# A graph network on one core: the matmuls of the column-form products, split into two of 64 weight columns

## The chip, the core and the metric

The kernel runs on one NeuronCore of one Trainium2 chip. The metric is the device time of one execution in microseconds (us), smaller is better. Before the change the median of three runs is 149.67 us (149.14 to 149.72).

## What is computed

Two graph layers over N = 96 nodes with 1024 features each, all in float32. The first is attention over the nodes, with six 1024 x 1024 products ahead of it, a mask made from 3168 edges, and one output product; the second is a graph attention layer with one 1024 x 1024 matrix. Cut to what matters here:

```python
q = x @ wq.T + bq;  k = x @ wk.T + bk;  v = x @ wv.T + bv
q2 = (q @ wiq.T + biq).reshape(N, 16, 64).transpose(1, 0, 2)   # k2, v2 alike, with wik and wiv
scores = einsum('hnd,hmd->hnm', q2, k2) / 8 + mask
out = einsum('hnm,hmd->hnd', softmax(scores), v2)              # back to N x 1024
x = layernorm(x + out @ wo.T + bo)
h = x @ W                                                      # second layer: leaky-relu edge weights,
...                                                            # sums over neighbours, elu
return layernorm(x + elu(h_prime))
```

## The kernel before, in words

The seven weight matrices wq, wk, wiq, wik, wv, wiv, wo are streamed from HBM in this order, each in four tiles of 256 output features (TR = 256, TPM = 4), so 28 tiles of 1 MB, numbered 0 to 27. SyncE's and ScalarE's queues each issue half of a tile (`load`, L314; L297 and L304 are the DMA issues) into one of six `raw` buffers; the issue for tile n waits until tile n - 6 has been transposed. After tiles 14 to 17 a quarter of the second layer's matrix `gat_w` (1 MB each) is loaded as well (L312).

VectorE transposes every tile in blocks of 32 x 32 from `raw` into one of six `wt` buffers, in two halves j of 1024 elements (`transpose_tile`, L604, the instruction at L620), and signals `wt_ready` after each half. It does this for the tiles in order, in one loop (L744), with other work written between them: `compare_keys` after tiles 6 to 9, `read_edges` and `build_mask` after tile 15, `read_count` after 17, `mask_scores` (L668) after tiles 18 to 21, `invert_rowsums`, `divide_mix(0)` and `evacuate_oT(0)` after tile 25, ahead of the transposes of 26 and 27.

TensorE takes the tiles in order. Tiles 0 to 19 (wq, wk, wiq, wik, wv) are "column-form": `column_products` (L883) keeps the result transposed, features on the 128 partitions of PSUM and the 96 nodes along the free axis. Of each tile it makes two chunks j, each with eight matmuls over the chunks k of the contraction, the weight block of 128 x 128 stationary and `rhs` of 128 x 96 moving. It waits for `wt_ready` before each chunk (L890) and, from turn 2, for ScalarE's reading of the PSUM bank `acc` two tiles before (L888). ScalarE's `evacuate` (L473, L480) adds the bias and writes qT, kT, q2T, k2T or vT. Between the tiles stand other pieces of TensorE work: a transpose of the biases in the middle of tile 1 (L869), transposes of the edges after 2 (L874 to L879), `spread_keys` (L921) after 4 to 7, the edge products (L946, L949) after 12, a transpose (L955) after 14, the attention scores (L962) after tile 17.

Tiles 20 to 23 (wiv) are "row-form" (`row_products`, L901, L910): vT is stationary and 256 weight columns move; each waits for its whole tile. Between them stand transposes of the probabilities (L1008), the mixing of heads (L973), which needs ScalarE's copy of v2 (L521), and transposes of the mixed result (L981). Tiles 24 to 27 (wo) are used by `project` (L986, L996), which is of the same shape as `column_products` but not touched by the change. Behind it come the products of the second layer (L1041 to L1067), two layer norms and the output.

One matmul in float32 is two records of weight load and matmul in the trace: a column-form tile of 16 matmuls shows 32 records of each. They are called passes below. The lines touched are L896 to L898; nothing else is.

Of the kernel before, what the change touches and what calls it, by code (L numbers as in the profile page):

```python
# [30 lines left out]
def build(nc, x, src, dst, edge_type_5, etw, wq, bq, wk, bk, wv, bv, wiq, biq, wik, bik, wiv, biv, wo, bo,  # L31
# [4 lines left out]
    N, F = x.shape  # L36
    P = 128
    KC = F // P
# [11 lines left out]

    EXP0, EXP_STEP, MANTISSA = 78, 4, 23
    WARM_UP = (8, 4)
    POOL_TURNS = 14
    POOL_SIDES = [(k, side) for k in range(6) for side in range(2)] + [(6, 1), (7, 1)]
    NEG = -1.0e30
# [2 lines left out]
    TR = 256  # L58
# [22 lines left out]
    def matrix_of(tile):  # L81
        return tile - tile % TPM

    ctx = ExitStack()
    with ctx:
        def sb(name, shape, dt=f32):
            return ctx.enter_context(nc.sbuf_tensor(name, shape, dt))

        def ps(name):
            return ctx.enter_context(nc.psum_tensor(name, [P, 512], f32))  # L90
# [5 lines left out]
        wt = sb("wt", [P, NWT, KC * TR])  # L96
# [87 lines left out]
        acc = [ps(f"acc{i}") for i in range(2)]  # L184
# [260 lines left out]
        def _(act):  # L445
# [72 lines left out]
            def evacuate_v2(half):  # L518

                act.wait_ge(tile_done, T_WIV + 2 * half + 2)  # L520
                nc.scalar.activation(v2[:, half * HALF:(half + 1) * HALF], wide[half][0:N, :], ACT.Copy  # L521
                                     ).then_inc(wide_read, 1)
# [40 lines left out]
            evacuate_v2(1)  # L563
            add_up(range(9, POOL_TURNS))
            act.wait_ge(mean_psum, 1)
# [28 lines left out]
        def _(dve):  # L594
# [192 lines left out]
            residual_1(1)  # L787
            dve.wait_ge(wa_ready, POOL_TURNS)
            dve.wait_ge(wa_dve_ready, 2 * KC - POOL_TURNS)
            nc.vector.tensor_reduce(wa_sum[:, :], wa.rearrange("p k a -> p a k"), AX.X, ALU.add  # L790
# [62 lines left out]
        def _(pe):  # L853

            pe.wait_ge(ident_ready, 1)
            for _ in range(WARM_UP[0]):
                nc.tensor.matmul(misc[3][:, 0:P], ident[:, :], ident[:, :], start=True, stop=True)
            pe.wait_ge(x_band_ready, 1)
            for k in range(KC):
                last = nc.tensor.transpose(misc[k // 4][:, (k % 4) * N:(k % 4 + 1) * N],  # L860
                                           x_band[:, k * P:(k + 1) * P], ident[0:N, 0:N])
                if k % 4 == 3:
                    last.then_inc(xT_psum, 1)
            for _ in range(WARM_UP[1]):
                nc.tensor.matmul(misc[3][:, 0:P], ident[:, :], ident[:, :], start=True, stop=True)

            def transpose_biases():
                pe.wait_ge(bias_in, 16 * 7)
                nc.tensor.transpose(misc[2][:, 0:NB * KC], bias_rows[:, :], ident[0:NB * KC, 0:NB * KC]  # L869
                                    ).then_inc(bias_psum, 1)  # L870
# [12 lines left out]
            def column_products(tile, rhs):  # L883

                turn = tile
                m, slot = matrix_of(tile), tile % NWT
                if turn >= 2:
                    pe.wait_ge(acc_read, turn - 1)  # L888
                for j in range(2):
                    pe.wait_ge(wt_ready, 2 * tile + j + 1)  # L890
                    for k in range(KC):
                        if tile == 1 and j == 0 and k == KC // 2:
                            transpose_biases()
                        if tile == 0 and j == 0 and k % 4 == 0:
                            pe.wait_ge(xT_ready, k // 4 + 1)
                        last = nc.tensor.matmul(acc[turn % 2][:, j * N:(j + 1) * N],  # L896
                                                wt[:, slot, k * TR + j * P:k * TR + (j + 1) * P],
                                                rhs[:, k, :], start=(k == 0), stop=(k == KC - 1))  # L898
                last.then_inc(tile_done, 1)

            def row_products(tile, part):  # L901
# [24 lines left out]
            for tile in range(T_WIV):  # L926
# [15 lines left out]
                if tile == EDGES_AT:  # L942
# [5 lines left out]
                    for c in range(EC):  # L948
                        last = nc.tensor.matmul(wide[0][0:N, 0:2 * N], src_hot[:, c, :],  # L949
                                                dst_pair[:, c, :, :].rearrange("p s n -> p (s n)"), start=False,  # L950
                                                stop=(c == EC - 1))
# [4 lines left out]
                if tile == 17:  # L956
                    pe.wait_ge(acc_read, T_WV)
                    pe.wait_ge(keys_compared, len(KEY_GROUPS))
                    for b in BANK_ORDER:
                        for hh in HEADS_OF[b]:  # L960
                            rows = slice(HD * (hh % 2), HD * (hh % 2) + HD)
                            last = nc.tensor.matmul(misc[b][0:N, slot_of(hh) * N:(slot_of(hh) + 1) * N],  # L962
                                                    q2T[rows, hh // 2, :], k2T[rows, hh // 2, :],
                                                    start=True, stop=True)
# [108 lines left out]
            pe.wait_ge(yT_ready, 4)  # L1073
            pe.wait_ge(wa_ready, POOL_TURNS)
            pe.wait_ge(wa_dve_ready, 2 * KC - POOL_TURNS)
            graph_products(0, (0, 4, 1, 5))
            pe.wait_ge(yT_ready, 8)
            for k in range(KC):
                last = nc.tensor.transpose(wide[k // 4][0:N, (k % 4) * P:(k % 4 + 1) * P], yT[:, k, :],
                                           ident[:, :])  # L1080
                if k % 4 == 3:
# [7 lines left out]
                             start=True, stop=True).then_inc(spread_psum, 1)  # L1089
# [3 lines left out]
                             start=True, stop=True).then_inc(mean_psum, 1)  # L1093
# [13 lines left out]
                             start=True, stop=True).then_inc(agg_psum, 1)  # L1107
# [25 lines left out]
```

## Time and profile before

| | |
|---|---|
| median of three runs | 149.67 us |
| the profiled execution, its own time | 149.5 us |
| its span, first to last instruction | 147.7 us |
| TensorE matmul busy | 137.9 us (93%), 1110 passes |
| TensorE weight load busy | 127.7 us (86%) |
| VectorE busy | 104.6 us (71%) |
| GpSimd / ScalarE busy | 76.8 us (52%) / 54.0 us (37%) |
| mean granted TensorE clock | 0.992 of full speed |

All times in the rows below are in us from the start of the span, durations named "mean ns" are in nanoseconds. PE is TensorE's matmul side, PEld its weight loads, DVE is VectorE, ACT ScalarE, POOL GpSimd, SP SyncE; a q behind a name is that engine's instruction queue. Matmuls are pipelined: the mean duration of one (277 ns) is much longer than the distance from one to the next, which is found as the busy time of a group divided by its count.

### The profile page before, as it was taken

The page shows a single profiled execution, that of the slowest core. Times are in us where ns is not written, and L with a number is a line of the kernel's source. Part 1 is how long each engine was busy: PE and PEld are TensorE (multiplying, and loading weights), DVE is VectorE, ACT ScalarE, POOL GpSimd, SP SyncE. Part 2 cuts the span into 40 slices and gives each one's busy share as a digit, 9 for nine tenths or more (in the row PEclk, how much of TensorE's full clock was granted, in tenths as well). Part 3 has the DMA queues.
Part 4 walks back from the last instruction along what each step waited for, and adds up shares of the span by engine and source line. Part 5 has one row for each costly group of instructions (what it writes and reads, how often), then busy time and mean ns, then how long its engine had stood idle before and what let it go on. Part 6 is the DMA issues. An engine that isn't in the chain of part 4 may idle for free.

```text
span 147.7 us, 2937 instructions
## 1 busy us (share of the span) xinstructions
PE 137.9 (93%) x1110; PEld 127.7 (86%) x1110; DVE 104.6 (71%) x205; ACT 54.0 (37%) x158; POOL 76.8 (52%) x76
## 2 busy tenths in 40 slices
PE   5989998999999999999999999999999999999920
PEld 5879998889899999999999997778899898877820
DVE  0357566799999998874608999997899024854462
ACT  3202121077847111121111389995854300053210
POOL 6998898996003900000072337889999993100010
PEclk9999999999999999999999999999999999999996
DMA  5999999999999999999999999999100000000003
GB/s 115 272 292 316 339 350 346 345 348 347 348 347 350 344 346 345 348 347 346 346 349 347 342 345 345 349 314 289 56 2 0 0 4 0 0 0 0 4 0 107
DMA packets 36175, 34.66 MB, mean 235 GB/s; under 512 B 2984, under 2 KB 35952, under 8 KB 36160
## 3 DMA queue, kind: packets, MB, share of 16 engines
q1 hardware_dynamic: 17920, 17.37, 38.5%
q10 hardware_dynamic: 17696, 16.98, 37.8%
q0 software_dynamic: 544, 0.12, 0.5%
q8 instruction: 9, 0.15, 0.4%
q14 instruction: 6, 0.05, 0.1%
HBM read 34.06 MB, written 0.39 MB: 233 GB/s over the span
## 4 chain that ended last, share of the span: by engine, by line
PE 61%; issue 12%; DMA 12%; DVE 10%; ACTq 2%; ACT 1%; POOLq 0%; POOL 0%; DVEq 0%
PE acc L896 39%; DMA raw<-in_L_gnn_wk 9%; PE wide L910 8%; PE misc L996 5%; DVE wt L620 4%; DVE scratch L706 3%; DMA x_nodes<-in_x 3%; PE misc L962 1%; PE wide L949 1%; PE misc L921 1%; PE acc L1041 1%; ACTq L297 1%; ACTq L304 1%; PE acc L973 1%; PE misc L1008 1%
## 5 line engine op out<-in xcount | busy, mean ns | idle before, releaser
L620 DVE STREAM_TRANSPOSE wt<-raw 128x1024 f32<-128x1024 f32 x56 | 65.9, 1218 | 16.3 <-DMA raw<-in_L_gnn_wv 6.6
L430 POOL TENSOR_TENSOR wa_prod<-gat_w_sb,gat_a_all 128x1024 f32<-128x1024 f32 x14 | 32.2, 2326 | 32.7 <-DMA gat_w_sb<-in_L_gnn_W 23.0
L896 PEld LDWEIGHTS acc<-xT,wt 128*128 128x128 f32 x384 | 43.7, 192 | 3.2 <-issue 1.8
L896 PE MATMUL acc<-xT,wt 128*128 128x96 f32 x384 | 45.4, 277 | 1.1 <-DVE wt L620 1.1
L498 ACT ACTIVATE wa_prod<-wa_prod 128x1024 f32<-128x1024 f32 x14 | 14.8, 1054 | 9.2 <-POOL wa_prod L430 7.1
L996 PE MATMUL misc<-qT,wt 128*128 128x96 f32 x128 | 15.0, 276 | 0.3 <-DVE qT L723 0.3
L996 PEld LDWEIGHTS misc<-qT,wt 128*128 128x128 f32 x128 | 14.7, 192 | 0.5 <-DVE qT L723 0.5
L896 PE MATMUL acc<-kT,wt 128*128 128x96 f32 x128 | 14.7, 275 | 0.0
L896 PEld LDWEIGHTS acc<-kT,wt 128*128 128x128 f32 x128 | 14.5, 192 | 0.0
L896 PE MATMUL acc<-qT,wt 128*128 128x96 f32 x128 | 14.5, 276 | 0.0
L910 PE MATMUL wide<-wt,vT 128*96 128x256 f32 x64 | 14.5, 380 | 0.0
L896 PEld LDWEIGHTS acc<-qT,wt 128*128 128x128 f32 x128 | 14.4, 192 | 0.1
L910 PEld LDWEIGHTS wide<-wt,vT 128*96 128x96 f32 x64 | 10.1, 163 | 3.0
L442 POOL TENSOR_TENSOR small<-small 96x1 f32<-96x1 f32 x2 | 1.1, 564 | 19.4 <-DVE small L689 19.4
L504 ACT ACTIVATE apart<-node_ids,edge_cols 128x96 f32<-128x96 f32 x25 | 7.2, 362 | 9.7 <-issue 9.7
L631 DVE SCALAR_TENSOR_TENSOR scratch<-misc,edge_cols,later 128x128 f32<-128x128 f32 x25 | 6.9, 337 | 0.0
L733 DVE SCALAR_TENSOR_TENSOR vT<-misc,biasT,xT 128x96 f32<-128x96 f32 x8 | 2.0, 310 | 6.5 <-PE misc L996 6.5
L414 POOL TENSOR_SCALAR probs<-probs 128x2400 bf16<-128x2400 bf16 x1 | 6.3, 6297 | 0.1
L489 ACT ACTIVATE probs<-probs,small 96x96 f32<-96x96 f32 x16 | 5.8, 367 | 0.3 <-issue 0.3
L434 POOL TENSOR_TENSOR wsum<-wsum,gat_w_sb 128x384 f32<-128x384 f32 x6 | 5.6, 930 | 0.5
L1041 PE MATMUL acc<-gat_w_sb,vT 128*96 128x256 f32 (+1 forms) x32 | 5.8, 328 | 0.0
L480 ACT ACTIVATE k2T<-acc,biasT 128x96 f32<-128x96 f32 x8 | 2.3, 336 | 9.4 <-PE acc L896 9.4
(170 smaller groups left out, 163.4 us busy)
## 6 DMA issues: line engine op xcount, KB each, us to landing
raw<-in_L_gnn_wk SPq DMA_DIRECT2D x8, 256.0 KB, 13.0
raw<-in_L_gnn_wk ACTq DMA_DIRECT2D x8, 256.0 KB, 13.7
raw<-in_L_gnn_wiq SPq DMA_DIRECT2D x8, 256.0 KB, 11.4
raw<-in_L_gnn_wiq ACTq DMA_DIRECT2D x8, 256.0 KB, 12.5
raw<-in_L_gnn_wik SPq DMA_DIRECT2D x8, 256.0 KB, 11.0
raw<-in_L_gnn_wik ACTq DMA_DIRECT2D x8, 256.0 KB, 10.0
gat_w_sb<-in_L_gnn_W SPq DMA_DIRECT2D x8, 256.0 KB, 11.6
gat_w_sb<-in_L_gnn_W ACTq DMA_DIRECT2D x8, 256.0 KB, 12.6
```

What stands on the lines that cost most here:

```text
L414: nc.gpsimd.tensor_scalar(src_hot, src_hot, 0.0, None, ALU.is_equal).then_inc(src_hot_ready, 1)
L430: nc.gpsimd.tensor_tensor(wa_prod[:, turn % 2, :], w_cols[:, k, :], gat_a_all[:, side, :], ALU.mult).then_inc(wa_prod_ready, 1)
L434: ins = nc.gpsimd.tensor_tensor(wsum[:, :], wsum[:, :], w_cols[:, k, 0:3 * P], ALU.add)
L489: nc.scalar.activation(probs[:, hh, :], probs[:, hh, :], ACT.Exp, bias=col(NMAX + 4 * b + slot_of(hh)), accum_out=col(ROWSUM + place_of(hh ...
L498: nc.scalar.activation(wa_prod[:, turn % 2, :], wa_prod[:, turn % 2, :], ACT.Copy, accum_out=wa[:, k, side:side + 1]).then_inc(wa_ready, 1)
L504: last = nc.scalar.activation(apart[:, j, :], node_ids[:, :], ACT.Square, scale=-1.0, bias=edge_cols[:, 1, DG * g + j:DG * g + j + 1])
L620: nc.vector.transpose(o, i).then_inc(wt_ready, 1)
L631: last = nc.vector.scalar_tensor_tensor(out=junk[0:EP, at + j * EP:at + (j + 1) * EP], in0=misc[g % 4][0:EP, j * EP:(j + 1) * EP], scalar= ...
L896: last = nc.tensor.matmul(acc[turn % 2][:, j * N:(j + 1) * N], wt[:, slot, k * TR + j * P:k * TR + (j + 1) * P], rhs[:, k, :], start=(k == ...
L910: last = nc.tensor.matmul(wide[t // 2][0:N, (t % 2) * TR:(t % 2 + 1) * TR], vT[:, k, :], wt[:, slot, k * TR:(k + 1) * TR], start=(i == 0), ...
L996: last = nc.tensor.matmul(misc[2 + t // 2][:, i * N:(i + 1) * N], wt[:, tile % NWT, at:at + P], oT[:, k, :], start=(i == 0 and k == 0), st ...
L1041: last = nc.tensor.matmul(acc[part][0:N, 0:cols.stop - cols.start], yT[:, k, :], gat_w_sb[:, k, cols], start=(k == 0), stop=(k == KC - 1))
```

## The change

In `column_products` each matmul with 128 weight columns becomes two with 64: columns 0 to 63 of the block go to PSUM partitions 0 to 63, columns 64 to 127 to partitions 64 to 127. Both read the same moving operand. Tiles 0 to 19 then have 32 matmuls (64 passes) instead of 16 (32 passes). The result, its place and all waits and signals are as before.

```diff
     WARM_UP = (8, 4)
+    PE_COLS = 64
     POOL_TURNS = 14
...
-                        last = nc.tensor.matmul(acc[turn % 2][:, j * N:(j + 1) * N],
-                                                wt[:, slot, k * TR + j * P:k * TR + (j + 1) * P],
-                                                rhs[:, k, :], start=(k == 0), stop=(k == KC - 1))
+                        for c in range(0, P, PE_COLS):
+                            at = k * TR + j * P + c
+                            last = nc.tensor.matmul(acc[turn % 2][c:c + PE_COLS, j * N:(j + 1) * N],
+                                                    wt[:, slot, at:at + PE_COLS], rhs[:, k, :],
+                                                    start=(k == 0), stop=(k == KC - 1))
                 last.then_inc(tile_done, 1)
```

## Rows read from the trace of the kernel before

**Rows 1.** Page, busy time by engine, and bytes per second in the 40 slices.

```profile
PE 137.9 (93%) x1110; PEld 127.7 (86%) x1110; DVE 104.6 (71%) x205; ACT 54.0 (37%) x158; POOL 76.8 (52%) x76
...
GB/s 115 272 292 316 339 350 346 345 348 347 348 347 350 344 346 345 348 347 346 346 349 347 342 345 345 349 314 289 56 2 0 0 4 0 0 0 0 4 0 107
```

**Rows 2.** Chain that ended last, in order of time: start, length, what.

```profile
24.54 3.78 PE acc L896 x32
28.32 0.54 PE misc L921 x2
...
41.31 18.04 PE acc L896 x160
...
79.44 2.11 PE misc L962 x32
81.55 7.32 PE acc L896 x64
...
99.89 1.33 PE acc L973 x16
...
104.49 4.41 DVE wt L620 x4
```

**Rows 3.** Waits: engine, line, released by; us in total, times, longest.

```profile
PE acc L896 <- DVE wt L620: 1.1, 2, 0.7
```

**Rows 4.** Groups of TensorE by shape: weights rows*columns, moving; busy us, mean ns.

```profile
L896 PE MATMUL acc<-qT,wt 128*128 128x96 f32 x128 | 14.5, 276 | 0.0
L910 PE MATMUL wide<-wt,vT 128*96 128x256 f32 x64 | 14.5, 380 | 0.0
L857 PE MATMUL misc<-ident 128*128 128x128 f32 x16 | 3.8, 431 | 1.6 <-POOL ident L346 1.6
...
L973 PE MATMUL acc<-late 96*96 96x64 f32 x32 | 3.0, 246 | 0.0
...
L1067 PE MATMUL misc<-gat_w_sb,kT 128*96 128x128 f32 x16 | 1.9, 271 | 0.0
...
L865 PE MATMUL misc<-ident 128*128 128x128 f32 x8 | 1.1, 278 | 0.0
```

**Rows 5.** Timeline of TensorE's matmuls, 79.78 to 80.2 us.

```profile
79.62 0.75 PE L962 MATMUL misc<-k2T,q2T 64*96 64x96 f32 x10
```

**Rows 6.** Timeline of VectorE, 23 to 112 us: start, length, what, count, idle before.

```profile
42.47 2.36 DVE L620 STREAM_TRANSPOSE wt<-raw 128x1024 f32<-128x1024 f32 x2
...
59.26 2.37 DVE L620 STREAM_TRANSPOSE wt<-raw 128x1024 f32<-128x1024 f32 x2 [0.63 <-DMA raw<-in_L_gnn_wik]
...
65.83 2.36 DVE L620 STREAM_TRANSPOSE wt<-raw 128x1024 f32<-128x1024 f32 x2
71.43 2.37 DVE L620 STREAM_TRANSPOSE wt<-raw 128x1024 f32<-128x1024 f32 x2 [3.25 <-DMA raw<-in_L_gnn_wv]
...
77.51 2.37 DVE L620 STREAM_TRANSPOSE wt<-raw 128x1024 f32<-128x1024 f32 x2 [3.40 <-DMA raw<-in_L_gnn_wv]
80.40 0.75 DVE L673 SCALAR_TENSOR_TENSOR probs<-misc,mask 96x96 f32<-96x96 f32 x4 [0.52 <-PE misc L962]
...
85.15 2.36 DVE L620 STREAM_TRANSPOSE wt<-raw 128x1024 f32<-128x1024 f32 x2
...
88.65 2.36 DVE L620 STREAM_TRANSPOSE wt<-raw 128x1024 f32<-128x1024 f32 x2
...
101.62 0.75 DVE L717 TENSOR_TENSOR late<-acc,small 96x256 f32<-96x256 f32 x2
104.01 0.56 DVE L723 TENSOR_TENSOR qT<-misc,biasT 128x384 f32<-128x384 f32 x1 [1.64 <-PE misc L981]
```

**Rows 7.** Timeline of weight loads, 87.5 to 90 us: row-form products begin.

```profile
88.62 1.33 PEld L910 LDWEIGHTS wide<-wt,vT 128*96 128x96 f32 x7
```

**Rows 8.** Timeline of ScalarE, 84 to 120 us: the copy of v2's first half.

```profile
97.52 0.59 ACT L521 ACTIVATE late<-wide 96x512 f32<-96x512 f32 x1
```

**Rows 9.** Groups of TensorE's weight loads, by shape.

```profile
L896 PEld LDWEIGHTS acc<-qT,wt 128*128 128x128 f32 x128 | 14.4, 192 | 0.1
```

## The prediction

> **What bounds the kernel now.** I read the busy shares first. TensorE is busy 93% of the span; the bytes per second stand at about 346 from the fifth slice to the twenty-sixth and fall away after 104 us [rows 1]. So two things run near their limit side by side: until 104 us the loads, all through TensorE. Which of the two sets the end is told by the chain that ended last: from 24.54 us to 104 us it stays on TensorE, then passes through VectorE's transposes of tiles 26 and 27 at 104.49 us [rows 2]. TensorE waited for VectorE's transposes only 1.1 us in all [rows 3]. So a slower TensorE is paid in full; a faster one is paid until the loads and VectorE's transposes, which come just ahead of it, take over. How far ahead they are I read from VectorE's timeline, next to the chain.
>
> **How one column-form pass is limited now.** 160 passes take 18.04 us on the chain, 112.8 ns each, and the by-shape groups give 14.5 / 128 = 113 ns; call it 112 [rows 2, 4]. What fills these 112 ns? The head mixing at L973 has 96 weight columns and only 64 moving ones: 1.33 us / 16 = 83 ns on the chain, 3.0 / 32 = 94 in the group with its starts [rows 2, 4]; I take 85. At L910 256 moving columns cost 14.5 / 64 = 226 ns, at L1067 128 moving ones 1.9 / 16 = 119 ns; the difference is 107 ns for 128 columns, 0.84 ns a column, so 96 moving columns need some 82 to 85 ns [rows 4]. The pass of 112 ns is thus longer than its moving side: it waits for the load of 128 weight columns. From 85 ns at 96 weight columns to 112 at 128 is again 0.84 ns a column, which makes a 64-column load 58 ns.
>
> **The change, part by part.**
>
> *Removed:* 20 tiles x 32 = 640 passes of 112 ns, 71.7 us of TensorE time. *Added:* 1280 passes with half the weights each, in 640 pairs. The moving side of a half pass is as long as before, since both halves stream the same 96 columns: 85 ns. So all depends on whether the two halves run beside each other. No row has a matmul of 64 or fewer columns, so I bound the pair: 85 ns if loads and streams of the halves overlap, 2 x 85 = 170 ns if they don't.
>
> The nearest row is the score product at L962, which uses 64 of the 128 rows, with heads alternately, four by four, on the lower and the upper half. Its 32 passes with 96 weight and 96 moving columns take 2.11 us on the chain, 66 ns each, less than the 85 that one alone needs [rows 2]. In the 0.42 us between 79.78 and 80.2 the timeline counts ten, two of which had begun before, if those in flight stand 85 ns apart over the 245 ns that one takes; eight starts in 0.42 us are 53 ns apart [rows 5]. The two halves of the array do run at the same time there, weight loads included, and four instructions are issued in some 105 ns. That is a split by rows and this is one by columns; but it is in float32, in this kernel, and nearest, so I take 85 ns for the pair and keep 170 as the other end. The Trainium skill (TensorE: Matmul & The Clock Gate, Part 3, Measured speedup) gives 2.38 times for three column tiles; no run here shows that yet.
>
> *Gain on TensorE alone:* 640 x (112 - 85) = 17.3 us. Little of it can reach the end.
>
> *What is late next.* Tile 9 is transposed by 42.47 + 2.36 = 44.83 us, and TensorE begins tile 9 at 41.31 + 32 x 0.112 = 44.9 us: its first chunk could begin some 1.2 us sooner, not more [rows 2, 6]. Tile 15 is ready at 61.6, tile 16 only at 68.2, tile 17 at 73.8, tile 18 at 79.88 us, the last two after 3.25 and 3.40 us of waiting for loads that run at the full 346 GB/s [rows 1, 6]. A faster TensorE doesn't bring those forward. With 85 ns it catches up in tiles 10 to 15 and then waits for data in tiles 16 to 18. The scores are done by about 77.5 us instead of 81.5.
>
> VectorE then begins its masking at L673 at 79.88 instead of 80.40: it had waited 0.52 us for the scores, and nothing else of its run to tile 25 was idle [rows 6]. So tile 20 is transposed at 85.15 + 2.36 - 0.52 = 86.99 us. TensorE's row-form products wait for the whole tile and their first load is now at 88.62 [rows 7]. They start 1.6 us sooner: **that is the whole gain that passes through tile 20**.
>
> Is it kept? From there TensorE is dense, and its work is unchanged. Tile 21 is ready at 88.65 + 2.36 - 0.52 = 90.5 [rows 6] and wanted at 90.5, a tile of 16 passes of some 216 ns after 87.0. The mixing of heads needs ScalarE's copy of v2, done at 97.52 + 0.59 = 98.1 us, and would now want it at 98.1 [rows 8]. VectorE's `divide_mix(0)` begins at 101.62 and gains 0.5, ending at 101.85 where L981 wants it at 101.9; `evacuate_oT(0)` moves from 104.01 to 102.4 [rows 6]; tiles 26 and 27 follow directly, if tile 27's load is in by 105.1 (the loads end near 104.7 by the slices). Each of these is tight, each could take some tenths away. I take 1.5 us, between 1.1 and 1.6. Behind 104.5 us all is shifted as it stands.
>
> *Switches of the array's layout.* Where the score-like products (64 rows) stand between full ones the pipeline empties. At the keys, tile 4 with its entry takes 3.78 us for 32 passes, against 3.58 at 112 ns, and two keys take 0.54 where two streams of 512 bf16 columns are 0.43 [rows 2]. That is 0.3 us for a way in and out, 0.15 a switch. The change puts such a switch where a full-width operation meets a column-form tile: into tile 0, around the biases (both already have one or are hidden early), around the edge transposes, the edge products and the count transpose, and into tile 20. The keys and scores have theirs already. After tile 9 there are five, 0.7 us. In the forecast they lie in time in which TensorE waits for data anyway; they cost if that cover is gone.
>
> *Nothing else moves.* No wait, DMA or signal is added; `tile_done` comes sooner, so the queues of SyncE and ScalarE and the transposes, which never waited for it, don't change. TensorE's instruction stream grows by 1280 records; each is issued in at most 26 ns in the score rows, 105 ns a pair, still below 112. Even at 105 ns the gain over tiles 10 to 19 (10 x 32 x 7 = 2.2 us) and the 1 us before them, less 0.7, come to more than 1.5.
>
> **Sum:** 149.5 us (the profiled execution: span 147.7 and 1.8 around it) - 1.5 = 148.0. The median of the runs shown is 0.17 above that execution; I forecast 148.1 us.
>
> **The rivals.**
>
> *A. The halves load one after the other.* The streams overlap but both halves draw their weights from the same 128 partitions, unlike the row split, where each half has its own. Then a pair is 2 x 58 = 117 ns, 5 more than now. It decides from some 110 ns a pair, where the gain after tile 9 no longer pays the switches. 640 x 5 = 3.2 us, and up to 1.0 for the switches, all on TensorE's path: 149.5 + 4.2 = 153.7 us. For it: the limit now is the load, and the columns to be loaded are as many as before. Against it: the passes at L962 start closer than one half's load allows [rows 5]. Chance 0.13.
>
> *B. No overlap of any kind.* Pairs of 170 ns: 640 x 58 = 37 us, less the 1.1 us of waiting: 186 us. The split by rows speaks against it [rows 2, 5]. A rule of the Trainium skill speaks for it (same page, Part 3, The mechanism): a weight load overlaps matmuls in flight only where the row groups differ, and here both halves use all rows. The rule doesn't hold for full-width passes here: 128 loads of 192 ns each take 14.4 us, one every 113 ns, beside matmuls of 276 ns at the same pace [rows 4, 9]. Chance 0.13.
>
> *C. Load-bound or issue-bound near 112.* The pair takes 110 to 113 ns: only the switches show, 149.5 to 150.4 us. The score rows bound the issue only where the queue was full before; a sustained rate of 27 ns an instruction would give 108 a pair. Chance 0.11.
>
> *D. The clock.* In the forecast TensorE waits up to 4 us ahead of tile 16 and 3 ahead of tile 17. The same matmul costs 3.8 / 16 = 238 ns a pass with its entry at the start, and 1.1 / 8 = 138 after it [rows 4]: a half clock doubles a pass (the clock digits don't show the first of these as slow). If it fell there and stayed low through tiles 18 and 19, their 64 pairs would cost 170 ns, 10.9 us from 79 to 90 and later: about 151 us. Against it: a wait of 3 us is followed by work each time, and tiles 16 and 17 have slack. Chance 0.04.
>
> **How the numbers follow.** The forecast has 0.59. A measurement of this kernel can tell about 0.5% (0.75 us). Faster by more than that: the forecast with nearly all of its own range, 0.58. Within: most of C and the weak end of the forecast, 0.14. Slower: A, B, D, the rest of C, 0.28. The forecast's own range is 147.4 to 149.0 (slow losses at v2 or the last loads; or 0.7 us more if loads and the tail gain together). For 8 in 10 I take in C, D and A with its bounds, up to 154.5, and leave out B: 147.0 to 154.5.
>
> **What would show it.** Right: L896 with 1280 records, 64 weight columns, in about 42 ns of busy time each; TensorE idle, released by VectorE at L620, ahead of tiles 16, 17 and 18; L962 ending near 77.5; L910 starting near 87.1; the DMA rate unchanged. A would show L896 dense at 58 ns a record and no idle time; B dense at 85; D a granted clock below one in the slices from 63 to 80 us. The forecast is wrong if the pair takes over 110 ns, or if L910 starts sooner but the end doesn't follow: then ScalarE's v2 copy, the transposes at L620 or tile 27's load is late, and the wait ahead of L973, L981 or L620 tells which.

## The result and the profile after

The changed kernel takes 149.01 us (median of 15 runs, 148.43 to 153.51) beside 149.69 us of the kernel before (149.06 to 150.49): a ratio of 0.9951, interval 0.9933 to 0.9969. The same kernel, run again beside the first experiments, gave 0.9963 (0.9931 to 0.9996). Medians and ranges here are of all runs of a kernel; the ratios leave out its slow runs, those over 1.5% above its fastest. So the change is faster by about 0.5%, some 0.7 us. Forecast was 148.1 us, a gain of 1.5 us (1%). The sign is right, the halves overlap as described, and half of the gain is missing.

The page of the changed kernel, its busy shares and the clock:

```profile
span 151.8 us, 4217 instructions
...
PE 126.3 (83%) x1750; PEld 113.2 (75%) x1750; DVE 109.2 (72%) x205; ACT 53.7 (35%) x158; POOL 77.2 (51%) x76
...
PEclk9999996599999999999999999999999999999998
...
q8 instruction: 14, 0.23, 0.7%
```

TensorE has 1750 instructions instead of 1110 and is busy for 126.3 us instead of 137.9 [rows 1]. This profiled execution took 153.51 us, though, and is no picture of the median: it holds a stall of 5.5 us, which VectorE's timeline from 17 to 25 us and GpSimd's beside it show (start, length, what):

```profile
17.81 1.25 DVE L621 STREAM_TRANSPOSE wt<-raw 128x1024 f32<-128x1024 f32 x1 [1.49 <-DMA raw<-in_L_gnn_wq]
18.98 0.11 DVE L749 SCALAR_TENSOR_TENSOR etw_a<-etw_all 96x4 f32<-96x4 f32 x1
19.02 5.51 DVE L754 TENSOR_SCALAR chunk_scale_i<-chunk_exp 128x25 int32<-128x25 int32 x1
```

```profile
18.97 5.52 POOL L396 TENSOR_TENSOR wa_prod<-keys_bf,own_place 64x3200 bf16<-64x3200 bf16 x1
```

An operation on 25 elements a partition that takes 0.17 us before the change stands for 5.51 us, until GpSimd's product of 5.52 us ends; VectorE's transposes, and TensorE behind them, stand too. I come back to it. For all readings below I use the profile of the same kernel run again (its own time 148.70 us, span 147.0, mean granted clock 0.985), to be held against the 149.5 us and 147.7 of the profile before.

Its page, TensorE's share and the bytes per second in 40 slices:

```profile
span 147.0 us, 4217 instructions
...
PE 124.4 (85%) x1750; PEld 111.4 (76%) x1750; DVE 104.0 (71%) x205; ACT 53.5 (36%) x158; POOL 77.3 (53%) x76
...
PEclk9999999999999999999999599999999999999998
...
GB/s 117 279 291 316 335 346 347 345 348 346 350 349 349 347 350 346 350 345 351 349 348 349 348 346 350 349 325 296 71 2 0 0 4 0 0 0 0 4 0 107
```

Its waits (us in total, times, longest):

```profile
PE acc L899 <- DVE wt L621: 9.8, 11, 2.1
```

TensorE gave back 13.5 us of busy time and now waits 9.8 us for transposed tiles, where it waited 1.1 us before [rows 3]. The bytes per second are the same in the slices of full load [rows 1]. TensorE's timeline from 44 to 91 us:

```profile
43.94 2.86 PE L899 MATMUL acc<-qT,wt 128*64 128x96 f32 x64 [1.56 <-DVE wt L621]
47.82 5.50 PE L899 MATMUL acc<-qT,wt 128*64 128x96 f32 x128 [1.02 <-ACT q2T L481]
...
67.23 0.85 PE L899 MATMUL acc<-xT,wt 128*64 128x96 f32 x14
68.74 2.36 PE L899 MATMUL acc<-xT,wt 128*64 128x96 f32 x50 [0.66 <-issue]
72.69 2.86 PE L899 MATMUL acc<-xT,wt 128*64 128x96 f32 x64 [1.59 <-DVE wt L621]
75.48 2.18 PE L965 MATMUL misc<-k2T,q2T 64*96 64x96 f32 x32
79.73 7.16 PE L899 MATMUL acc<-xT,wt 128*64 128x96 f32 x128 [2.08 <-DVE wt L621]
87.96 3.23 PE L913 MATMUL wide<-wt,vT 128*96 128x256 f32 x14 [1.08 <-DVE wt L621]
```

A tile is now 64 passes in 2.86 us, and two tiles in a row 128 passes in 5.50: the second tile adds 2.64 us for 32 pairs, 83 ns for a pair of half passes, where a full pass took 112 [rows 4]. The scores (L965) end at 77.66 instead of 81.55 us. Then TensorE waits, 2.08 us ahead of tile 18 alone. VectorE's timeline shows what it waits for:

```profile
71.29 2.37 DVE L621 STREAM_TRANSPOSE wt<-raw 128x1024 f32<-128x1024 f32 x2 [3.08 <-DMA raw<-in_L_gnn_wv]
...
78.34 2.37 DVE L621 STREAM_TRANSPOSE wt<-raw 128x1024 f32<-128x1024 f32 x2 [4.37 <-DMA raw<-in_L_gnn_wv]
80.64 0.71 DVE L674 SCALAR_TENSOR_TENSOR probs<-misc,mask 96x96 f32<-96x96 f32 x4
...
85.35 2.36 DVE L621 STREAM_TRANSPOSE wt<-raw 128x1024 f32<-128x1024 f32 x2
...
99.88 2.37 DVE L621 STREAM_TRANSPOSE wt<-raw 128x1024 f32<-128x1024 f32 x2 [0.59 <-DVE small L743]
...
102.37 0.75 DVE L718 TENSOR_TENSOR late<-acc,small 96x256 f32<-96x256 f32 x2
103.76 0.56 DVE L724 TENSOR_TENSOR qT<-misc,biasT 128x384 f32<-128x384 f32 x1 [0.64 <-PE misc L984]
104.23 4.62 DVE L621 STREAM_TRANSPOSE wt<-raw 128x1024 f32<-128x1024 f32 x4
```

Held against [rows 6], one line at a time: tile 17's transposes begin 0.14 us sooner, but tile 18's 0.83 us later (78.34 instead of 77.51), after 4.37 us of waiting for the load instead of 3.40. The masking no longer waits for the scores, as forecast, and still begins later than before, 80.64 instead of 80.40. Tiles 26 and 27 follow only 0.26 us sooner, and the last column-form products of the tail end 0.7 us sooner, at 121.50. The change touched no load. Why is tile 18's load late?

### The profile page after: what moved, and what is told of

Read it like the earlier page. It is cut to its first block, busy times and chain, and to the rows that moved or that the text cites. A ratio compares the mean times of both kernels' runs of the same rounds, so it can differ in the third digit from the quotient of the medians.

```text
span 151.8 us, 4217 instructions
## 1 busy us (share of the span) xinstructions
PE 126.3 (83%) x1750; PEld 113.2 (75%) x1750; DVE 109.2 (72%) x205; ACT 53.7 (35%) x158; POOL 77.2 (51%) x76
## 4 chain that ended last, share of the span: by engine, by line
PE 32%; issue 16%; DMA 15%; ACT 12%; DVE 12%; ACTq 10%; POOL 1%; POOLq 0%; DVEq 0%
PE acc L899 13%; PE misc L999 9%; DMA raw<-in_L_gnn_wo 8%; DMA raw<-in_L_gnn_wq 6%; DVE wt L621 6%; ACTq L294 5%; ACT apart L505 5%; DVE chunk_scale_i L754 4%; PE misc L858 2%; ACTq L298 2%; ACT late L508 2%; ACTq L313 2%; ACT kT L481 1%; PE wide L952 1%; PE acc L1044 1%
## 5 line engine op out<-in xcount | busy, mean ns | idle before, releaser
L899 PE MATMUL acc<-xT,wt 128*64 128x96 f32 x768 | 38.1, 258 | 10.8 <-DVE wt L621 8.4
L899 PEld LDWEIGHTS acc<-xT,wt 128*64 128x64 f32 x768 | 35.2, 145 | 14.1 <-issue 10.5
L913 PE MATMUL wide<-wt,vT 128*96 128x256 f32 x64 | 14.5, 380 | 0.6 <-DVE wt L621 0.6
L899 PE MATMUL acc<-qT,wt 128*64 128x96 f32 x256 | 11.5, 247 | 1.8 <-ACT q2T L481 0.9
L899 PE MATMUL acc<-kT,wt 128*64 128x96 f32 x256 | 11.6, 247 | 1.5 <-issue 1.5
L913 PEld LDWEIGHTS wide<-wt,vT 128*96 128x96 f32 x64 | 10.1, 163 | 3.7 <-issue 0.7
L899 PEld LDWEIGHTS acc<-qT,wt 128*64 128x64 f32 x256 | 10.9, 137 | 2.2 <-ACT q2T L481 1.1
L899 PEld LDWEIGHTS acc<-kT,wt 128*64 128x64 f32 x256 | 10.8, 137 | 2.1 <-issue 1.9
L481 ACT ACTIVATE qT<-acc,biasT 128x96 f32<-128x96 f32 x8 | 2.3, 338 | 14.6 <-PE acc L899 11.7
```

What stands on the lines that cost most here:

```text
L899: last = nc.tensor.matmul(acc[turn % 2][c:c + PE_COLS, j * N:(j + 1) * N], wt[:, slot, at:at + PE_COLS], rhs[:, k, :], start=(k == 0), sto ...
L913: last = nc.tensor.matmul(wide[t // 2][0:N, (t % 2) * TR:(t % 2 + 1) * TR], vT[:, k, :], wt[:, slot, k * TR:(k + 1) * TR], start=(i == 0), ...
```

## What the experiments had to tell apart

A product in float32 shows as two passes, so the change alternates between the halves of the array's columns in groups of two. The pair's cost of 83 ns could hang on this order of issue (first theory) or hold for any (rival). For the missing gain there were three theories: the stall above (theory S); the switches of the array's layout, between full-width and half-width products (theory W); the larger instruction stream of TensorE, which comes in by DMA and so shares the engines of the loads (theory F).

All kernels compute the whole reference. Each experiment's ratio is against the kernel before, run beside it.

**The change again.** No edit.

> The changed kernel itself, profiled once more, since the profile at hand has a stall of 5.5 us on VectorE at L754 that the kernel before doesn't have (there the same instruction takes 0.17 us). Theory 1: the stall is an accident of when VectorE reaches L754 against GpSimd's 5.5 us product at L396; without it the pair of halves takes 83 ns, L913 starts about 87 to 87.5 us, and the span is 146.5 to 147.4 against 147.7 us. Theory 2: the stall belongs to the change in every run; then it stands in this profile too, with a span of 150 us and more.

Measured: 149.97 us (148.42 to 153.77, 12 runs), 0.9963 (0.9931 to 0.9996). It confirms the small gain, and its profile is the one read above.

### How the halves overlap

**All eight products of the lower half, then all eight of the upper.** The loop over the halves goes outside the one over k, which makes groups of 16 passes:

```diff
-                    for k in range(KC):
-                        for c in range(0, P, PE_COLS):
+                    for c in range(0, P, PE_COLS):
+                        for k in range(KC):
```

> The same matmuls, but all eight of columns 0 to 63 ahead of all eight of columns 64 to 127, so that neighbours in the queue lie in the same half. If the gain of the pair is overlap of the two halves, and the engine looks only some instructions ahead, a half pass takes 80 to 85 ns nearly always, a tile 64 x 83 ns = 5.3 us instead of 3.6, and with 20 tiles, less some waiting, the kernel takes 175 to 186 us. If a half pass by itself were cheap (42 ns each, no overlap needed), or the engine looked further ahead than 16 passes, it would stay near 149 us.

Measured: 164.09 us (163.62 to 164.39), 1.0932 (1.0876 to 1.0988). The chain that ended last is all TensorE here; two of its lines, five tiles and three tiles in a row:

```profile
47.28 21.35 PE acc L899 x320
...
79.91 12.98 PE acc L899 x192
```

192 half passes in 12.98 us are 67.6 ns each, between the 41.5 of the change and 85 of no overlap. A group of 16 costs 16 x 67.6 = 1082 ns = 13 x 83: three of sixteen are hidden. So the order of issue counts, as the first theory has it, but by less than expected: it is as if the other half started while the last three passes of a group run. The 175 us and more that stood against this kernel assumed next to nothing hidden.

**Four products for each half in turn**, groups of eight passes:

```diff
-                    for k in range(KC):
+                    for k0 in range(0, KC, 4):
                         for c in range(0, P, PE_COLS):
+                            for k in range(k0, k0 + 4):
```

> The full change with four matmuls (8 passes) of the lower half, then four of the upper. In e2 a group of 16 passes of one half took 13 x 83 ns before the other half's group began, and in the score product of the kernel before a group of 8 took 5 x 84: the next half starts when three passes of the half before are left. If that is the rule, groups of eight take 5 x 83 = 415 ns, 52 ns a half pass, 3.3 us a tile (2.7 in the changed kernel, 3.6 before); the time is near the changed kernel's, 148.6 to 149.3. If instead any two halves within 16 passes overlap fully, the half pass stays at 42 ns; if only neighbours do, it is 65 or more and the kernel slower than before.

Measured: 148.88 us (148.67 to 155.88, 6 runs), 0.9937 (0.9913 to 0.9962). TensorE's timeline has two tiles in a row as

```profile
59.92 6.67 PE L900 MATMUL acc<-kT,wt 128*64 128x96 f32 x128
```

about 51 ns a half pass with the tail of the last one in it. Three of eight hidden gives (8 - 3) x 83 / 8 = 52, the figure expected, so the same three fit both kernels. A pair at 102 ns is a third of the way back from 112 to 83, and yet the total is that of the change: the missing gain doesn't hang on TensorE's pace.

**Quarters.** `PE_COLS = 32`, four products for each k.

> Four matmuls of 32 weight columns in place of two of 64. If four quarters overlap as two halves do, the moving side still sets 83 ns for all four, TensorE is as fast as in the changed kernel and the time is the same within 0.5%, 149.0 us. If issue limits at some 26 ns an instruction, the eight instructions of one group of four take 208 ns, a tile 6.7 us, and the kernel takes over 200 us; at 15 ns an instruction 120 ns, near the 112 of the kernel before and 150 to 153 us.

Measured: 196.36 us (195.76 to 197.41), 1.3082 (1.2993 to 1.317). Page and groups by shape (busy us, mean ns, idle before and its releaser):

```profile
PEclk9999859759996699588599978699999999999998
...
q8 instruction: 24, 0.39, 0.9%
```

```profile
L899 PE MATMUL acc<-xT,wt 128*32 128x96 f32 x1536 | 44.0, 276 | 26.1 <-issue 23.2 <-DVE wt L621 2.9
...
L899 PE MATMUL acc<-qT,wt 128*32 128x96 f32 x512 | 16.6, 306 | 14.2 <-issue 14.2
```

Two groups alone have 37.4 us of idle time that no other work accounts for ("issue"). The queue that brings TensorE's instructions (q8) moved 24 blocks, 16 KB each by its 0.39 MB. Before it moved 9, with the change 14. With the third group of this line the idle time is 45.1 us in 17 pauses, nearly all of the 47.4 us by which the span grew. Set beside q8's transfers, each of the 17 ends 2.5 to 3.0 us after the fetch of a block began (counted out of the trace). So TensorE stands for want of instructions. Not all of the loss need be that: the granted clock is 0.89 on average here, and 0.74 from 60 to 100 us. The halves' overlap itself goes further in quarters: from 44.82 us on, at full clock, 76 quarter passes take 1.84 us with the tail of the last one, at most 97 ns for four. This pointed to theory F.

### Where the missing gain went

**GpSimd's product held back** until VectorE's short operation is done (for theory S):

```diff
+            pool.wait_ge(chunk_scale_ready, 1)
             nc.gpsimd.tensor_tensor(
...
```

> The full change, and GpSimd's product at L396 waits until VectorE's L754 is done, so the two can't meet. If that meeting costs the 5.5 us of VectorE in the runs above 150 us, they vanish here: all runs between 148.3 and 149.6, median 148.8. If the spread has another cause (the clock, the fetches), it stays: several runs of ten above 150.5.

Measured: 148.91 us (148.18 to 149.44, 11 runs), 0.9941 (0.9915 to 0.9967). The short operation takes 0.17 us:

```profile
16.83 0.17 DVE L755 TENSOR_SCALAR chunk_scale_i<-chunk_exp 128x25 int32<-128x25 int32 x1
```

Without the stall the median is still that of the change. S explains the profile after, not the missing half.

**Splits only from a tile on.** One constant decides it; tiles below it are issued as before:

```diff
+    SPLIT_FROM = 4
...
-                        for c in range(0, P, PE_COLS):
+                        cols = PE_COLS if tile >= SPLIT_FROM else P
+                        for c in range(0, P, cols):
...
```

> Only tiles 4 to 19 are split; tiles 0 to 3 are as before. Theory 1: what makes VectorE's L754 meet GpSimd's product at L396 in some runs of the changed kernel is the early fetch of a TensorE instruction block (at 14.5 us instead of 19.6), which delays one DMA engine and with it the second half of tile 2 by 1.1 us. Then here the second half of tile 2 is transposed at about 15.9 us as before, L754 takes 0.2 us, and none of the runs is 1.5 us or more above the lowest. Theory 2: the stall has nothing to do with that; runs spread from 148.4 to 153 us as with the full change. The median is 148.7 by theory 1 (tile 18's loads still late), and 149.0 to 149.9 by theory 2.

Measured from tile 4: 148.96 us (148.57 to 149.73, 12 runs), 0.995 (0.9926 to 0.9973).

`SPLIT_FROM = 8`:

> Tiles 8 to 19 are split, between e5 (from 4) and e9 (from 12). By theory 1 the delay of one DMA engine goes with the ninth block of TensorE's instruction stream, which comes at about 86 to 88 us here: tiles 18 to 20 are in time (tile 20 transposed at 87.0), of tiles 22 to 25 the last of the 16 DMA engines lands 1.0 to 1.3 us after the others, tile 25's transpose starts at 99.4 to 99.8 with a wait, and the median is 148.3 to 148.9, behind e9's 147.6. By theory 2' (only splitting before tile 8 does harm) tile 25 is in time and the median is 147.6.

Measured: 148.84 us (147.73 to 153.53, 12 runs), 0.993 (0.99 to 0.996).

`SPLIT_FROM = 12`:

> Tiles 12 to 19 are split. Theory 1: the full change brings TensorE's instruction stream from 9 blocks of 16 KB to 14, the ninth of them at 73 us (79.8 in e5) instead of 137, and with the ninth one DMA engine falls 1.1 us behind the others, which delays tile 18 or 20 and tiles 24 and 25. Here the ninth block comes after 105 us. TensorE still catches up before tile 18 (8 tiles x 0.9 us). So tile 18 is transposed at 77.5, masking waits for nothing, tile 20 is ready at 87.0, tile 25's transpose starts at 98.6 to 98.8 with no wait for its load, and the whole 1.4 to 1.5 us of the prediction comes through: 148.2 us. Theory 2: loads are late whenever TensorE is ahead, whatever its instruction stream; then tile 25's transpose starts at 99.7 again and the median is 148.7 to 149.0.

Measured: 147.64 us (147.42 to 153.75, 6 runs), 0.9867 (0.9838 to 0.9896). **Eight tiles split bring 2.0 us, twenty bring 0.7.**

`SPLIT_FROM = 18`:

> Only tiles 18 and 19 are split. TensorE is then behind, as before, until 81.5 us and gains 2 x 32 x 29 ns = 1.9 us in these two, which brings L910's successor to VectorE's limit; by theory 1 (tile 18's transpose came 0.83 us late in the changed kernel since its extra instruction blocks delay one DMA engine) tile 18 is transposed at 77.5 us as before, masking waits 0.5 us for the scores as before, tile 20 is ready at 87.5 and the row-form products start 1.0 to 1.1 us sooner than before: 148.6 us, so as fast as or faster than the full change with 1/10 of its splitting. By theory 2 (tile 18 late by chance or by other causes) it isn't faster than the full change's best runs, and tile 18's transpose may be late here too.

Measured: 148.66 us (148.02 to 155.29, 12 runs), 0.9923 (0.9896 to 0.995).

From 4 and from 8 on the intervals overlap that of the change, so these two gain nothing over it that could be told; from 12 on the gain lies clear of theirs. From 18 on only two tiles are faster and the scores again end too late: the masking waits 0.60 us for them. Theory W doesn't fit: splitting from 4 leaves out the switches of tiles 0 to 3 and gains nothing over the change, and from 8 and from 12 on the same switches are there (nothing but column-form tiles stands between 8 and 12), yet the two differ by 0.9 us by their ratios, with intervals that don't meet. Where each loses shows in VectorE's timeline, 76 to 105 us. From tile 4:

```profile
77.38 2.37 DVE L622 STREAM_TRANSPOSE wt<-raw 128x1024 f32<-128x1024 f32 x2 [3.31 <-DMA raw<-in_L_gnn_wv]
79.68 0.71 DVE L675 SCALAR_TENSOR_TENSOR probs<-misc,mask 96x96 f32<-96x96 f32 x4
...
84.56 2.37 DVE L622 STREAM_TRANSPOSE wt<-raw 128x1024 f32<-128x1024 f32 x2
...
96.64 2.37 DVE L622 STREAM_TRANSPOSE wt<-raw 128x1024 f32<-128x1024 f32 x2 [0.46 <-DMA raw<-in_L_gnn_wo]
...
99.75 2.37 DVE L622 STREAM_TRANSPOSE wt<-raw 128x1024 f32<-128x1024 f32 x2 [0.67 <-DVE small L744]
...
102.24 0.75 DVE L719 TENSOR_TENSOR late<-acc,small 96x256 f32<-96x256 f32 x2
```

From tile 12:

```profile
77.22 2.37 DVE L622 STREAM_TRANSPOSE wt<-raw 128x1024 f32<-128x1024 f32 x2 [3.30 <-DMA raw<-in_L_gnn_wv]
79.52 0.71 DVE L675 SCALAR_TENSOR_TENSOR probs<-misc,mask 96x96 f32<-96x96 f32 x4
...
84.23 2.35 DVE L622 STREAM_TRANSPOSE wt<-raw 128x1024 f32<-128x1024 f32 x2
...
98.44 2.37 DVE L622 STREAM_TRANSPOSE wt<-raw 128x1024 f32<-128x1024 f32 x2 [0.28 <-DVE small L744]
...
100.93 0.75 DVE L719 TENSOR_TENSOR late<-acc,small 96x256 f32<-96x256 f32 x2
...
102.80 4.61 DVE L622 STREAM_TRANSPOSE wt<-raw 128x1024 f32<-128x1024 f32 x4
```

From tile 4, tile 18 is in time and the masking begins at 79.68 (forecast for the change 79.88); tile 20 is ready at 84.56 + 2.37 = 86.93 (forecast 86.99). Then the transposes of tile 24 wait 0.46 us for its load and tile 25's follows late: `divide_mix(0)` begins at 102.24. From tile 12 neither tile's load is late, it begins at 100.93, and tiles 26 and 27 at 102.80 instead of 104.49. There, too, TensorE is ahead and the masking waits for no scores, so a TensorE that is ahead doesn't by itself make the loads late.

What makes loads late is in their landings. A tile comes in by 16 DMA engines, with four landing events of each, 64 in all (eight and 128 for tiles 20 to 23). Counted out of the trace, in ns from the span's start: the fifth from the end, the last, and the distance; ahead of them how many blocks of instructions q8 moved, and when the ninth began.

```
kernel          blocks  ninth       tile 18             tile 20             tile 22             tile 25
before           9      137   us    77202 77486  284    83245 83539  294    89299 89579  280    98724 98936  212
change again    14       73.0 us    76933 78318 1385    83774 84525  751    89815 90529  714    99361 99802  441
from tile 4     13       79.8 us    77080 77360  280    83335 84540 1205    89850 90610  760    98490 99669 1179
from tile 8     12       87.6 us    76844 77405  561    82879 83285  406    88955 90294 1339    97983 99313 1330
from tile 12    11      103.5 us    76954 77197  243    82984 83257  273    89046 89268  222    98050 98363  313
```

Before and from tile 12 the last four trail by 0.2 to 0.3 us in all of these tiles. In the others the first of these tiles to land after the ninth block trails by 1.2 to 1.4 us, and it is tile 18, 20 and 22 as that block moves from 73 to 80 and 88 us. In the change again all but the last four landings of tile 18 were 0.27 us sooner than before, and the last one 0.83 us later. In the kernel split in fours, and in the one where GpSimd waits, which have the change's 14 blocks, it is tile 18 too; split from tile 18 (9 blocks) it is none. The same step shows within one profile, which leaves out that a whole stream can lie some tenths to a microsecond later in one profile than in another (tile 18 is in at 77.20 us from tile 12, and at 78.20 in the fastest kernel below, neither with a trail). From the last landing of the tile ahead to that of the late tile it takes 7.05 us in the change again (tiles 17 to 18), 4.18 from tile 4 (19 to 20) and 3.98 from tile 8 (21 to 22), where the kernel before has 6.08, 3.04 and 2.99: 1.0 to 1.1 us more. A block's own transfer takes as long, 1.1 us by its record in the trace.

The ninth block isn't the only one that does this. In the kernel before, the first block is fetched at 19.6 us; the last four landings trail by 0.20 us in tile 3, by 1.25 to 1.48 us in tiles 4 to 9, and by 0.3 again from tile 16 on, when three more blocks have come. The blocks in between add no such trail. This would follow if the blocks went to eight of the engines in turn: the first puts one engine behind, the next seven bring others level with it, and the ninth puts the first one behind again. No row names an engine, so it stays a reading that fits and isn't shown. Nor is it always the ninth: in the two profiles with the stall (the change, and the projection split too, below) the ninth comes at 78.9 and 77.2 us, tiles 18 to 22 trail by at most 0.7 us, and only tile 23, after the eleventh, trails by 1.7 and 1.9. With the halves apart, where the loads don't run at their full rate, tile 14 already trails by 1.6.

So theory F fits the times and the landings of every kernel without a stall that keeps its loads at the full rate: a fetched block makes the last landings late by about its own 1.1 us. Where each would show was on record for the splits from 12 and from 8 before they ran, and came out.

The Trainium skill (Advanced Engine Details and Errata, ISA Cache) gives TensorE's instructions in cache lines of 16 KB, 256 instructions each. The pages of the profile agree: with a weight load for each matmul, 2 x 1110 instructions are 8.7 times 256 and came in 9 blocks, 2 x 1750 are 13.7 and came in 14, 2 x 3030 in the quarters are 23.7 and came in 24. (Split from tile 18, 2 x 1174 are 9.2 and came in 9, so the last part isn't always counted.)

A second cost of the same blocks lies on TensorE itself. TensorE's timeline, from tile 12:

```profile
85.25 1.05 PE L901 MATMUL acc<-xT,wt 128*64 128x96 f32 x20 [1.10 <-issue]
86.84 7.12 PE L915 MATMUL wide<-wt,vT 128*96 128x256 f32 x32 [0.55 <-DVE wt L622]
```

A block's fetch begins at 82.7 us; TensorE stands from 84.15 and goes on at 85.25, in the midst of tile 19. In the change again it goes on at 68.74 after a fetch that began at 66.3. In both, 2.4 to 2.6 us lie between the start of the fetch and the next pass, as in the quarters above, where such gaps add up to 45.1 us. Both gaps here lie ahead of waits for transposes and cost nothing.

### Splitting what sets the end

Once the loads are in, a faster pass should be paid in full where the chain lies on TensorE, and no load is there to be held up.

**The change, and the projection with wo (L996 before) split too:**

```diff
-                        last = nc.tensor.matmul(misc[2 + t // 2][:, i * N:(i + 1) * N],
-                                                wt[:, tile % NWT, at:at + P], oT[:, k, :], ...)
+                        for c in range(0, P, PE_COLS):
+                            last = nc.tensor.matmul(misc[2 + t // 2][c:c + PE_COLS, i * N:(i + 1) * N],
+                                                    wt[:, tile % NWT, at + c:at + c + PE_COLS], oT[:, k, :], ...)
```

> The changed kernel, with the matmuls of the output product wo (project, 128 passes) split into halves of 64 weight columns too. 64 of these passes stand after the last transposed tile on the chain that sets the end (114.8 to 122.0 us before), with nothing loaded and nothing for VectorE to do ahead of them. If TensorE's gain is lost in the changed kernel only because loads and transposes hold it, here it must come through: 64 x (112 - 83) ns = 1.9 us less a switch or two of 0.15, so 147.3 us against 149.0 for the changed kernel (1.5% below the kernel before). If something else caps the gain, it stays at 149.

Measured: 147.73 us (146.69 to 150.95, 6 runs), 0.9813 (0.9758 to 0.9869). By the ratios that is about 2 us less than the change again beside it, with an interval 1.7 us wide; 1.7 to 1.9 were expected.

**Tiles 18 and 19, the projection, and the neighbour sums (L1058 before):**

```diff
+    SPLIT_FROM = 18
...
-                    last = nc.tensor.matmul(sums_banks[half][:, k * N:(k + 1) * N], x1_banded[:, c:c + P],
-                                            attention[:, :], start=True, stop=True)
+                    for d in range(0, P, PE_COLS):
+                        last = nc.tensor.matmul(sums_banks[half][d:d + PE_COLS, k * N:(k + 1) * N],
+                                                x1_banded[:, c + d:c + d + PE_COLS], attention[:, :],
+                                                start=True, stop=True)
```

> The splits only where TensorE is what the end waits for: tiles 18 and 19, the 128 passes of wo (project) and the 16 of sum_neighbours. Over e7: 64 x 29 ns = 1.9 us less 0.2 for switches behind 114.8 us, and 16 x 29 = 0.5 less 0.3 for switches at sum_neighbours: 146.7 us, 2.0% below the kernel before, with no runs above 148. If the early stall and the late loads of the full change have nothing to do with its number of instructions, some runs will be at 150 here too.

Measured: 146.78 us (146.32 to 147.49, 6 runs), 0.9798 (0.976 to 0.9837). TensorE's timeline:

```profile
113.68 5.50 PE L1002 MATMUL misc<-qT,wt 128*64 128x96 f32 x128 [1.29 <-DVE qT L725]
...
127.19 1.54 PE L1065 MATMUL misc<-attention,scratch 96*64 96x96 f32 x32
```

The same products before, in the timeline and in the groups by shape:

```profile
114.81 7.38 PE L996 MATMUL misc<-qT,wt 128*128 128x96 f32 x64 [0.30 <-DVE qT L723]
```

```profile
L1058 PE MATMUL misc<-attention,scratch 96*128 96x96 f32 x16 | 2.0, 278 | 0.0
```

The last 64 full passes of the projection took 7.38 us; as 128 half passes they take 5.50, 1.9 us less. The neighbour sums take 1.54 instead of 2.0 us.

**Both: tiles 12 to 19, the projection and the neighbour sums.**

> The same, with wo (project) and sum_neighbours split as in e8. Theory 1: 0.4 us below e8, 146.4 us. Theory 2: at or above e8's 146.8.

Measured: 145.95 us (145.6 to 148.85, 6 runs), **0.9748 (0.9715 to 0.9781)**. It is the fastest kernel here: 3.7 us less than before, and five times the gain of the change.

## Where the prediction was right, and the step that failed

- *The pair takes 85 ns, bounds 85 and 170:* 83 measured. The nearest row, the scores on alternate halves of the rows [rows 5], was the right one to go by. Rival A (117 ns) and B (170) didn't happen, nor C. A rule of the Trainium skill spoke for B (TensorE: Matmul & The Clock Gate, Part 3, The mechanism): by it a load overlaps matmuls in flight only where row groups differ. Both halves use all rows here, for which the prediction had 170 ns a pair; it is 83, so the measurement decides against the rule.
- *17.3 us gained on TensorE alone, little of which reaches the end:* right, as 640 x (112 - 83) is 18.6. 9.8 us turned into waiting for transposes, spread over eleven waits. Of the places forecast, tiles 17 and 18 have theirs (1.59 and 2.08 us). Tile 16 has none, since TensorE comes to it later than forecast: it waited 1.56 us for tile 9's transposes, which the working had, and 1.02 us at tile 10 for ScalarE's evacuation of q2T, which it had not. That cost nothing at the end.
- *Masking at 79.88, tile 20 ready at 86.99, the row-form products 1.6 us sooner:* this is where it came out short. Masking began at 80.64, tile 20 was ready at 87.71, and L913 began at 87.96, 0.74 us sooner instead of 1.6.
- *"Nothing else moves": the step that failed.* I wrote that no DMA is added, and priced the longer instruction stream by the time that TensorE takes to issue it. The DMA cost of those instructions was left out, a term put at nothing. But 640 more matmuls with 640 more weight loads are 5 more blocks of 256 instructions, and these come in while the loads run at 346 GB/s with VectorE waiting for them, and after the ninth the last landings of the tiles trail by up to 1.4 us. In the kernel before, that block came at 137 us, after the last load. Where it is kept behind tile 25's load, from tile 12, the kernel has the whole forecast gain and more: 2.0 us where 1.5 were forecast. Where the other 0.5 us come from is open; in that profile the loads are in 0.3 to 0.6 us sooner than before (tile 18 at 77.20 instead of 77.49, tile 25 at 98.36 instead of 98.94), and the interval of the ratio leaves room for 1.6 us.
- *Is it kept downstream?* I named tile 25 and `divide_mix(0)` as tight. They were. Tile 25's transposes begin at 99.88 us; in the kernel before the row was

```profile
99.13 2.37 DVE L620 STREAM_TRANSPOSE wt<-raw 128x1024 f32<-128x1024 f32 x2
```

  The row of the change again names L743, which had ended at 99.29, and the last landing at 99.80 is what they waited for. `divide_mix(0)` begins at 102.37 instead of 101.62. Tiles 26 and 27 gain only 0.26 us, and TensorE, dense from 103.72 us on, ends the projection 0.7 us sooner.
- *Switches of 0.15 us, hidden:* no run priced one by itself. Nothing in the totals needs more for them than forecast.
- *Rival D, the clock:* its mechanism did occur, in the change again. By windows, the granted clock was 0.52 from 80.9 to 84.3 us, after TensorE had waited 2.08 us:

```profile
77.00:80.90 3.90, 1.82 (x39) 1.69 (x37) 2.56 (x4) 0.57 (x2) 2.40 (x2) 1.00 1.10 349
80.90:84.30 3.40, 3.40 (x50) 3.40 (x47) 3.37 (x8) 0.76 (x1) 0.00 (x0) 0.52 1.10 348
84.30:88.00 3.70, 2.62 (x61) 2.46 (x58) 3.67 (x10) 3.28 (x14) 2.38 (x1) 0.98 1.11 346
```

(us, then the busy time of TensorE, its loads, VectorE, ScalarE and GpSimd, the clock, the DMA share, GB/s.) In those 3.4 us the clock stood at the lower of its two levels, 1.2 GHz of 2.4, and TensorE got through some 50 passes; tiles 18 and 19 took 7.16 us together where two tiles in a row took 5.50 at full clock, 1.7 us longer. They still ended ahead of tile 20's transposes, with 1.08 us of waiting to spare, so it cost nothing. The chance of 0.04 was for a cost, and the cost stayed away only by that cover.

What stays open: which DMA engine fetches which block, and so why the first and the ninth tell and those between them don't. Nor does any run add blocks alone: in each kernel more blocks also mean more tiles split. A kernel with blocks added and no products changed would part the two; it was not tried.

## What to carry to other kernels

Where matmuls are bound by loading weights and stream fewer columns than they load (here 96 beside 128, in float32), issue each as two column halves, alternating; here the pair cost the stream of one. But count the instructions added as bytes loaded: do it where TensorE sets the end, and leave it out where loads do. The mean rate of DMA was the same, about 346 to 350 GB/s, with and without the late landings; a tile waits for its last transfer.

## What the runs showed of the hardware that was not expected

- How far TensorE's column halves overlap depends on the order: 41.5 ns a half pass in groups of two, 51 in groups of eight, 67.6 in groups of sixteen.
- Fetching TensorE's own instructions goes with late loads: the last four of a tile's 64 landings trail by 1.4 us with the change, and by 1.25 to 1.48 us in the kernel before, in tiles 4 to 9 behind the first block.
- TensorE can stand for its instructions: with 24 blocks 45.1 us in 17 pauses, each ending 2.5 to 3.0 us after a fetch began.
- VectorE's operation on 128x25 elements took 5.51 us where it began 0.05 us (the change) and 0.07 us (projection too) after GpSimd's product. In the other profiles it began ahead of it or at most 0.02 us behind, and took 0.17. The Trainium skill (SBUF — State Buffer, SBUF: two separate sides) has an exclusive lock for ports that VectorE and GpSimd share, held for a whole instruction. The end of the stall at 24.53 us beside the product's at 24.49 agrees. VectorE was first by 0.46 us before (17.08 against 17.54), and by 0.15 in the change again (18.26 against 18.41).
